# Attention's output product with its weights stationary, and normalisation roots on GpSimd, in a three-layer block on one core

### What does this kernel compute?

```python
def _layernorm(x, axis=-1, eps=1e-05):
    return (x - mean(x)) / sqrt(var(x) + eps)

# attention: 16 heads, 4 key/value heads, D = 64, rotary positions, causal softmax
y = softmax(mask(q @ k.T / sqrt(D))) @ v
return y.reshape(B, T, H * D) @ Wo

# experts: 64 of them, 8 groups, best 4 groups, best 8 experts, 64 slots each
scores = sigmoid(tokens @ router_w)
...                       # groups by their best score, top 8 of what is left
prior = cumsum(onehot) - onehot        # the slot of a token in its expert
expert_out = (silu(dispatch @ gate_w) * (dispatch @ up_w)) @ down_w
output = scatter_add(weight * expert_out) + shared_expert(tokens)

x = x + 0.5 * ffn(_layernorm(x))
x = x + attention(_layernorm(x))
x = x + 0.5 * ffn(_layernorm(x))
```

### What does the change do?

The output product of a pair is one matmul with `wo` as the stationary operand, whose result is transposed; once a batch VectorE copies the sum, TensorE turns it back through bank 2, and VectorE adds it to x. GpSimd takes the inverse roots of the layer norms with a power of -0.5. The first layer norm goes by groups of four tiles, and GpSimd normalises the fourth tile of each. Scores, choices and markings go by groups of four tiles; those of the last expert layer's first groups, and the normalisation of its first twelve tiles, are placed into attention's last batch and tail. Sigmoid's table is loaded by an activation of one element ahead of its use. The shared expert's products and the slot ranges are placed later, and the last chunk's one-hot product goes part by part. Casts and clears of constants go to GpSimd.

```diff
+        LOGITS_AT = (((4, 0), (5, 0), (6, 0), (7, 0)), ((2, 0), (3, 0), (5, 0), (4, 0)))
...
-        LN_TILES = ([range(TILES)], [range(TPB), range(TPB, TILES)], [range(12), range(12, TILES)])
-        PARTS_BEFORE = (0, 1, 3)
-        LN_BANK = ((0, 1, 2, 3), (5, 6, 7, 7), (0, 1, 2, 3))
+        LN_TILES = ([range(4 * g, 4 * g + 4) for g in range(4)], [range(TPB), range(TPB, TILES)], [range(12), range(12, TILES)])
+        PARTS_BEFORE = (0, 4, 6)
+        LN_BANK = ((0, 1, 2, 3), (5, 6, 7, 7), (2, 1, 0, 1))
...
-        BODY = ("q2", "kv0", "kv1", "q3", "kT0", "q0", "kT1", "q1")
+        BODY = ("q2", "kv0", "kv1", "q3", "oT", "kT0", "q0", "kT1", "q1")
+        LAST = ("q2", "q3", "oT")
 
         def use(b, name, last=False):
 
             if isinstance(b, int) and b < 0:
                 return PROLOGUE.index(name)
-            return b * len(BODY) + (len(PROLOGUE) + (("q2", "q3") if last else BODY).index(name))
+            missing = 0 if isinstance(b, int) and b == 0 and BODY.index(name) < BODY.index("oT") else 1
+            return b * len(BODY) + (len(PROLOGUE) - missing + (LAST if last else BODY).index(name))
...
+            def inverse_root(ln, part):
+
+                tiles = LN_TILES[ln][part]
+                q = slice(tiles[0], tiles[-1] + 1)
+                pool.wait_ge(s_var, PARTS_BEFORE[ln] + part + 1)
+                nc.gpsimd.tensor_scalar(std[:, q], meanvar[:, q, 1], EPS, None, ALU.add).then_inc(s_eps, 1)
+                pool.wait_ge(s_eps, PARTS_BEFORE[ln] + part + 1)
+                nc.gpsimd.tensor_tensor(rstd[:, q], std[:, q], minus_half[:, :].to_broadcast([P, len(tiles)]), ALU.pow)                    .then_inc(s_rstd, 1)
...
                 widen(b, 4)
+                if last:
+                    inverse_root(2, 0)
                 widen(b, 5)
...
+            nc.gpsimd.memset(minus_half[:, :], -0.5)
+            for g in range(4):
+                inverse_root(0, g)
+                pool.wait_ge(s_rstd, g + 1)
+                i = 4 * g + 3
+                nc.gpsimd.tensor_scalar(xn[:, i, :], x[:, i, :], meanvar[:, i, 0:1], rstd[:, i:i + 1],
+                                        ALU.subtract, ALU.mult).then_inc(s_xn_pool, 1)
...
             gather(0)
+            inverse_root(1, 0)
+            inverse_root(1, 1)
...
             widen(B, -1)
+            inverse_root(2, 1)
             gather(1)
...
+            def router(n, g):
+
+                pe.wait_ge(s_xnT, 8 * n + g + 1)
+                to, at = LOGITS_AT[n][g]
+                for i in range(4 * g, 4 * g + 4):
+                    last = mm(bank[to][:, at + i % 4 * E:at + (i % 4 + 1) * E], xnT[:, i * P:(i + 1) * P],
+                              w_router[:, :], start=True, stop=True)
+                last.then_inc(s_rt, 1)
+
+            def shared_gate_up(r):
+
+                for w, o in ((w_sg, 0), (w_su, 2)):
+                    for half in range(2):
+                        last = mm(bank[r + o][half * I:(half + 1) * I, :], w[:, :],
+                                  xnT[:, (2 * r + half) * 512:(2 * r + half + 1) * 512], start=True, stop=True)
+                last.then_inc(s_sgu, 1)
+
             def ffn(n):
                 ln = 2 * n
 
-                def router(g):
-
-                    pe.wait_ge(s_xnT, 4 * ln + g + 1)
-                    for i in range(4 * g, 4 * g + 4):
-                        last = mm(bank[4 + i // 8][:, (i % 8) * E:(i % 8 + 1) * E], xnT[:, i * P:(i + 1) * P],
-                                  w_router[:, :], start=True, stop=True)
-                    if g % 2:
-                        last.then_inc(s_rt, 1)
-
                 if n == 0:
                     pe.wait_ge(s_wr, 16)
-                if n == 0:
-                    ln_transposes(ln, 0)
                     for g in range(4):
-                        if g < 3:
-                            ln_transposes(ln, g + 1)
-                        router(g)
+                        ln_transposes(ln, g)
+                        router(n, g)
+                    pe.wait_ge(s_ws, 64)
+                    shared_gate_up(0)
                 else:
-                    for g in range(3):
-                        router(g)
                     ln_transposes(ln, 3)
-                    router(3)
-
-                if n == 0:
-                    pe.wait_ge(s_ws, 64)
-                for r in range(2):
-                    for w, o in ((w_sg, 0), (w_su, 2)):
-                        for half in range(2):
-                            last = mm(bank[r + o][half * I:(half + 1) * I, :], w[:, :],
-                                      xnT[:, (2 * r + half) * 512:(2 * r + half + 1) * 512], start=True, stop=True)
-                    last.then_inc(s_sgu, 1)
+                    router(n, 3)
+                    shared_gate_up(0)
+                shared_gate_up(1)
...
+                    if 1 <= c < 5:
+                        shared_down(c - 1)
...
+                def near_combine_last():
+
+                    c = CH - 1
+                    for part, ready in ((0, s_hi), (1, s_mid), (2, s_yw)):
+                        pe.wait_ge(ready, CH * (n + 1))
+                        if part == 0:
+                            pe.wait_ge(s_noh, CH * (n + 1))
+                        for b, cols in ((0, slice(0, NEAR)), (1, slice(NEAR, FT))):
+                            covering = [q for q in range(4) if WINDOWS[q][0] < cols.stop and WINDOWS[q][1] > cols.start]
+                            for q in covering:
+                                t0, t1 = max(WINDOWS[q][0], cols.start), min(WINDOWS[q][1], cols.stop)
+                                at = W_AT[q] + t0 - WINDOWS[q][0]
+                                last = mm(bank[NEAR_BANK[b]][:, t0 - cols.start:t1 - cols.start],
+                                          yw[:, 4 * c + q, part, :], near_onehot[:, c % 2, at:at + t1 - t0],
+                                          start=False, stop=(q == covering[-1] and part == 2), skip_group_check=True)
+                            if part == 2:
+                                last.then_inc(s_nsum, 1)
...
-                    wait(pe, s_oadd, b)
+                    wait(pe, s_ocopy, b)
+                mm(bank[7][:, 0:T], wo[:, q, :], yT[:, q, :], start=(q == 0), stop=(q == PAIR - 1)).then_inc(s_o, 1)
+
+            def o_transposes(b, to=2):
+
+                wait(pe, s_ocopy, b)
                 for j in range(TPB):
-                    last = mm(bank[7][:, j * C:(j + 1) * C], yT[:, q, j * P:(j + 1) * P], wo[:, q, :],
-                              start=(q == 0 and j == 0), stop=(q == PAIR - 1 and j == TPB - 1),
-                              skip_group_check=True)
-                last.then_inc(s_o, 1)
+                    last = nc.tensor.transpose(bank[to][:, j * C:(j + 1) * C], oT[:, j * P:(j + 1) * P], ident)
+                return last
...
+                    if p == 3 and not first:
+                        wait(pe, s_pcopy, use(b, "oT", last))
+                        o_transposes(b).then_inc(s_proj, 1)
                     if p >= 3 or not first:
                         o_proj(b, p - 3)
+                    if last and p == PAIR - 1:
+                        pe.wait_ge(s_pcopy, use(b, "oT", last) + 1)
+                        ln_transposes(2, 0)
...
-                    ln_transposes(2, p)
+                    if p == 0:
+                        pe.wait_ge(s_max, B * H)
+                        router(1, 0)
+                        ln_transposes(2, 1)
+                    if p == 1:
+                        router(1, 1)
+                        ln_transposes(2, 2)
+                        pe.wait_ge(s_pt, B * H)
+                        router(1, 2)
+                pe.wait_ge(s_y, B * PAIR)
+                o_transposes(B, 6).then_inc(s_otr, 1)
...
-            def root(ln, part):
-
-                tiles = LN_TILES[ln][part]
-                q = slice(tiles[0], tiles[-1] + 1)
-                act.wait_ge(s_var, PARTS_BEFORE[ln] + part + 1)
-                nc.scalar.activation(std[:, q], std[:, q], ACT.Sqrt).then_inc(s_std, 1)
...
+            def score(n, g):
+
+                act.wait_ge(s_rt, 4 * n + g + 1)
+                to, at = LOGITS_AT[n][g]
+                nc.scalar.activation(scores[:, 4 * g:4 * g + 4, :], bank[to][:, at:at + 4 * E], ACT.Sigmoid)                    .then_inc(s_sc, 1)
+
+            def mark(n, r):
+
+                act.wait_ge(s_marked, 4 * n + r + 1)
+                q = slice(4 * r, 4 * r + 4)
+                nc.scalar.activation(sel[:, :, q].rearrange("p e i -> p i e"), left[:, q, :], ACT.Relu,
+                                     scale=-1.0).then_inc(s_sel, 1)
+
+            def load_table(k, function):
+
+                nc.scalar.activation(table_here[:, k:k + 1], ident[0:1, 0:1], function)
...
-                root(2 * n, n)
-                for g in range(3 * n, 3):
-                    copy_xnT(2 * n, g)
-                for r in range(2):
-                    if r == 1:
```

(223 more changed lines are left out.)

32 lines of the change are left out of this document (11 added, 21 removed).

### What does the profiler show before the change?

How to read it: one execution, slowest core, us unless ns; L and a number is a source line. 1 busy time by engine, 2 the same in 40 slices (tenths; PEclk the granted TensorE clock), 3 DMA queues, 4 the chain that set the end, 5 groups by cost and what they waited for, 6 DMA issues and landing times.

```text
span 499.4 us, 11752 instructions
## 1 busy us (share of the span) xinstructions
PE 416.1 (83%) x3536; PEld 300.0 (60%) x3536; DVE 342.5 (69%) x1517; ACT 310.8 (62%) x1013; POOL 189.4 (38%) x245
## 2 busy tenths in 40 slices
PE   0946789964799999997999979999999683678994
PEld 0825567742477676774776756777766462556772
DVE  4797588877766676754766646667677379758873
ACT  1456545431788788875887857888878554654541
POOL 2002777003353633622626335337332000277700
PEclk9985599997899999997999999999999977559998
DMA  8952222001001011011011110111111020222202
GB/s 258 416 178 60 78 74 75 15 3 43 23 22 44 23 43 44 23 45 24 21 38 26 43 24 22 42 28 37 32 33 24 1 84 1 60 78 77 78 11 86
DMA packets 24080, 29.18 MB, mean 58 GB/s; under 512 B 7888, under 2 KB 18256, under 8 KB 23760
## 3 DMA queue, kind: packets, MB, share of 16 engines
q1 hardware_dynamic: 20800, 21.41, 14.9%
q0 software_dynamic: 3072, 6.30, 4.7%
q10 hardware_dynamic: 144, 0.76, 0.5%
HBM read 15.87 MB, written 4.19 MB: 40 GB/s over the span
## 4 chain that ended last, share of the span: by engine, by line
PE 59%; DVE 11%; issue 10%; ACT 8%; POOL 7%; DMA 3%; SPq 0%; ACTq 0%; DVEq 0%; POOLq 0%
PE bank L706 9%; PE bank L728 9%; PE bank L598 5%; POOL bufB L370 5%; PE bank L697 5%; PE bank L694 5%; PE bank L740 4%; PE bank L679 4%; PE bank L649 3%; PE bank L715 2%; PE bank L582 2%; PE bank L556 2%; PE bank L492 2%; DMA x<-x_dram 1%; PE bank L543 1%
## 5 line engine op out<-in xcount | busy, mean ns | idle before, releaser
L370 POOL DMA_INDIRECT bufB<-gather_table,token_u x64 | 65.1, 1018 | 95.8 <-DVE token_u L1115 76.9
L927 ACT COPY bufB<-bank 128x384 f32<-128x384 f32 x128 | 61.4, 480 | 49.0 <-PE bank L706 41.4
L404 POOL TENSOR_TENSOR inv_wide<-rinv,const 128x256 f32<-128x256 f32 x64 | 47.2, 738 | 81.6 <-DVE rinv L1331 81.6
L706 PE MATMUL bank<-const,bufC 128*128 128x128 f32 x384 | 69.1, 289 | 0.5 <-ACT bufC L920 0.5
L1343 DVE TENSOR_TENSOR bufB<-bank,bufB 128x256 f32<-128x256 f32 x64 | 27.1, 424 | 57.3 <-ACT bufB L933 57.3
L920 ACT ACTIVATE bufC<-bufB,nmax 128x256 f32<-128x256 f32 x128 | 64.1, 501 | 0.0
L706 PEld LDWEIGHTS bank<-const,bufC 128*128 128x128 f32 x384 | 41.9, 142 | 36.0 <-issue 31.5
L918 ACT ACTIVATE bufC<-bufB,nmax 128x128 f32<-128x128 f32 x128 | 52.3, 408 | 8.2 <-DVE nmax L1353 8.1
L395 POOL TENSOR_TENSOR bufA<-bufA,const 128x512 f32<-128x512 f32 x32 | 37.6, 1177 | 50.2 <-DMA bufA<-bufA 50.2
L1353 DVE CUSTOM_DVE_ANT_0 bufB<-bank,const 128x256 f32<-128x256 f32 x128 | 53.6, 419 | 0.0
L1350 DVE CUSTOM_DVE_ANT_0 bufB<-bank,const 128x128 f32<-128x128 f32 x128 | 35.9, 280 | 9.7 <-issue 7.6
(11 more groups left out here) (163 smaller groups left out, 906.4 us busy)
## 6 DMA issues: line engine op xcount, KB each, us to landing
bufA<-bufA SPq DMA_DIRECT2D x128, 64.0 KB, 2.0
w_gu<-gate_up_dram SPq DMA_DIRECT2D x1, 4096.0 KB, 12.8
w_down<-down_dram SPq DMA_DIRECT2D x1, 2048.0 KB, 17.1
gather_table<-xn SPq DMA_DIRECT2D x2, 1024.0 KB, 10.5
x<-x_dram SPq DMA_DIRECT2D x4, 256.0 KB, 6.3
gather_table<-wdense SPq DMA_DIRECT2D x2, 512.0 KB, 4.0
bufB<-gather_table,token_u POOLq DMA_INDIRECT x64, 2.7
const<-shape_constants_dram ACTq DMA_DIRECT2D x1, 747.0 KB, 5.1
```

Of the source, the lines that this page charges most:

```text
L370: nc.gpsimd.indirect_dma_start(out=rows[:, j, :], out_offset=None, in_=table, in_offset=bass.IndirectOffsetOnAxis(ap=token_u[:, j:j + 1], ...
L706: last = nc.tensor.transpose(bank[4 + h % 2][:, t * P:(t + 1) * P], pr[:, h % 4, t * P:(t + 1) * P], ident)
L927: nc.scalar.copy(pT[:, h % 4, :], bank[4 + h % 2][:, 0:3 * P]).then_inc(s_pt, 1)
```

### How long did it take before?

| what | value |
|---|---|
| time, median of 3 | 500.32 us (499.0 to 500.65) |
| time of the profiled execution | 501.31 us |
| its span | 499.4 us |
| granted TensorE clock, mean | 0.908 |
| busy PE / DVE / ACT / POOL | 83% / 69% / 62% / 38% |
| chain that ended last: PE / DVE / issue / ACT / POOL | 59% / 11% / 10% / 8% / 7% |

### What happened to the run time?

New time over old: 1.0094, so slower.

The changed kernel takes 505.09 us (median of 4, 503.94 to 505.62) against 500.49 us of the kernel before in the same comparison: a ratio of 1.0094, interval 1.0064 to 1.0124. The profiled execution took 503.94 us, with a span of 501.9 us and a mean granted clock of 0.901. The forecast was 479 us. The two traces show less of the loss than the medians: their executions took 501.31 us before and 503.94 us after, 2.6 us apart instead of 4.6.

What follows compares the result with a forecast made beforehand. TensorE was taken to set attention's pace, with 59% of the span on the chain that ended last. Savings of 3.5 + 7 + 7.5 + 2.5 + 1 = 21.5 us gave 479 us, between 468 and 489.

Steps and rivals of the forecast that it cites:

- Slot preparation: In the expert layers, ahead of the gathers: shorter preparation of the slots gives 1 us.
- The work moved into attention's tail: Before the second expert layer: half of 14.2 us of choosing moves into VectorE's waits, part refills the tail; 7.5 us saved.
- The transposed product: Attention's output products: 0.52 instead of 0.61 us each, 6 us saved, less 2.5 us for turning back; net 3.5 us.
- The start: Before the first expert layer: with groups of four tiles, choosing begins at about 13.5 instead of 20.6 us; 7 us saved.
- The split near product: Last near product, 2.00 us, in both expert layers: two of three parts run before the last arrives; 2.5 us saved.
- The rival named in the prediction: Attention's shared bank holds TensorE 2 to 3 us a batch, GpSimd's power 3 us a group; 502 us, slower 0.05.

### Why was the prediction wrong?

The forecast was 479 us, a sum of five savings worth 21.5 us; measured were 505.09 us, 4.6 us more than before. The main cause is that two pieces of work were put into TensorE's queue where other work stood behind them: the shared expert's down products, between the products that prepare the slots, and a router product (the logits of four tiles for the second expert layer), ahead of attention's last output product. With the down products of the first expert layer back in their old places, together with the VectorE product that feeds them, and the router product behind the last output product, the kernel took 494.78 us, 0.9910 (0.9882 to 0.9937) of the kernel before, where the changed kernel stands at 1.0094 (1.0064 to 1.0124). That is still 15.8 us above the forecast, because each of the five savings was also sized too high.

- **Slot preparation, forecast 1 us saved.** This step failed with its sign. The prediction saw the shorter slot ranges and took the move of the shared expert's down products for free. Before, they filled TensorE's waits ahead of the prefix sums and while VectorE built the slot ranges. After, four of them, 2.07 us each at the lower clock, stand between the eight chunks of slots that TensorE prepares one after another: the granted clock there was 0.50, the 1.2 GHz level. A chunk that ScalarE had paced at 1.39 us took 2.65 us. Moving these products alone, in the kernel before, made it 504.58 us, a ratio of 1.0091 (1.0056 to 1.0126); putting the first layer's back in the changed kernel took 3.5 us off its median.

- **The work moved into attention's tail, forecast 7.5 us saved.** The step that failed is the place on TensorE that was taken as free. The mechanism, choosing experts in VectorE's waits, worked: from attention's last addition to x to the end of the last marking of chosen experts it took 16.6 us (407.60 to 424.17) instead of 20.7 (403.68 to 424.42), 4.2 us less, if not 7.5. But as much was lost ahead of that addition: from the last batch's first key/value projection to the product behind the second layer's prefix sums it took 90.73 us (335.05 to 425.78) instead of 90.80 (335.44 to 426.24). The prediction asked only whether VectorE had room and not what the new router product would wait for on TensorE. It was issued ahead of the last output product and waited 4.13 us, for a copy on ScalarE that stood behind a marking, which waited for VectorE. So the output product, whose operand was ready at 400.09 us, started at 405.12, and the last addition to x came at 407.60 instead of 403.68. With the router product behind it the output product started 0.06 us after its operand, that whole stretch took 86.81 us (332.95 to 419.76), 4.0 us less than before, and the kernel 498.29 us, 0.9958 (0.9933 to 0.9983) of the kernel before. The Trainium skill says in "TensorE: Matmul & The Clock Gate", in Part 2 on what happens when a matmul is issued, that matmuls stay in program order and only weight loads are pulled ahead; the trace agrees, with the 5.03 us that a ready product stood there.

- **The transposed product, forecast 3.5 us saved.** The term was mis-sized: it measured nothing. The prediction compared the busy time of a product, 0.61 us, with half the busy time of a query projection, two products of 256 columns, 0.52 us. But half of a pipelined pair is not the time of one product alone. From its start to the next instruction a product takes 0.54 us before and 0.53 us after, and the weight load that fell away had run behind the matmuls: in one product before, the loads stand from 173.85 to 174.38 us and the matmuls from 173.96 to 174.57. The same section of the Trainium skill says that the next weights load while the present matmul runs, and the trace agrees: one load less gave 0.01 us. The two transposes take 0.22 us once a batch. Alone, in the kernel before, the product in transposed form took 500.88 us, a ratio of 1.0003 (0.9980 to 1.0026).

- **The start, forecast 7 us saved.** Right in direction, 2.6 us in size (the product behind the first layer's prefix sums started at 36.52 instead of 39.11 us). The root left ScalarE, but GpSimd takes 0.23 us for the addition, 1.04 us for the power and 0.87 us for its tile, one after another, and so a group of four tiles came every 2.3 us. The first scores were there at 14.51 us, not 12, but VectorE had to normalise all four groups first, and waited for each: it did its casts at 16.81 us and began to choose at 17.44, not 13.5.

- **The split near product, forecast 2.5 us saved.** Mis-sized. The last one-hot product of an expert layer sums outputs that come in three parts, the low part last. In the second layer the copy of that sum follows the end of the low part by 1.64 us (493.80 to 495.44) instead of 2.07 us before (490.31 to 492.38), 0.4 us less: the product waited for the one-hots of the last windows until 493.10 us, 0.7 us ahead of the low part's end, so the earlier parts had little time to run in. In the first layer it is 0.4 us as well (1.64 instead of 2.08 us). No run took this split by itself.

- **The rival named in the prediction**, a turned result that holds TensorE 2 to 3 us a batch and a power on GpSimd of 3 us a group, 502 us together, came near the measured time by luck. The power takes 1.04 us for four columns, not 3, and 2.29 us for twelve. With the transposed product alone in the kernel before, a batch took 0.13 us more (32.21 instead of 32.08), so no wait of 2 to 3 us a batch was there. A slower end came, but from neither place that the prediction looked at.

What is left open: with both orders changed the kernel is 10.3 us faster than the changed kernel by the medians, and 9.2 us by the ratios to the kernels before that ran with each, which is more than the two stretches gave back in the traces, 2.8 and 3.9 us. Some 2.2 us of the rest lie in the second expert layer: it took 67.46 and 67.47 us in the traces of the two kernels with the router product behind the output product and 69.66 and 69.74 us in those of the two with it ahead, where TensorE's clock rose later, one trace for each kernel. Why the clock rose later was not separated. The second expert layer's shared products were not put back in the changed kernel; in the kernel before, putting them into the loop made that layer 2.96 us longer.

### What carries over to other kernels?

Work that is moved into another engine's idle time has two prices: its own duration in the queue where it lands, at the clock of that stage, and the wait of its inputs, which everything behind it in that queue then shares. Before such a move, read which engine paces the stretch and by how much (here 0.70 us a chunk), and ask what stands behind the moved instruction that is already ready. A saving read from busy times of pipelined matmuls should be checked by start-to-start times: the weight load that already ran behind a matmul gave 0.01 us here when it went.

### What did the runs show of the hardware that was not expected?

GpSimd's power with an exponent of -0.5 took 1.04 us on 128x4 and 2.29 us on 128x12, 1.25 us more for eight columns more: an estimate from the two is 0.4 us and 0.16 us for each column. The line of the larger one, timeline of the changed kernel in attention's last batch:

```profile
384.11 2.29 POOL L394 TENSOR_TENSOR rstd<-std,minus_half 128x12 f32<-128x12 f32 x1
```

One program does not have its clock back at one time. The first expert layer is the same code in the changed kernel and in the kernel with the router product moved; windows of the two, with the granted clock as the third figure from the right:

```profile
61.00:64.00 3.00, 3.00 (x44) 2.58 (x44) 1.70 (x6) 0.79 (x3) 2.08 (x4) 0.50 0.26 72
64.00:67.00 3.00, 2.76 (x36) 2.00 (x28) 1.64 (x4) 1.10 (x2) 2.39 (x3) 0.83 0.30 86
```

```profile
61.00:64.00 3.00, 3.00 (x57) 2.26 (x55) 2.75 (x11) 1.03 (x3) 2.21 (x3) 1.00 0.28 71
64.00:67.00 3.00, 1.67 (x20) 1.19 (x20) 2.64 (x7) 2.20 (x5) 2.39 (x3) 1.00 0.33 95
```

The first was still at 1.2 GHz from 61 to 64 us, with TensorE busy for the whole of it, where the second was at 2.4 GHz, and that layer took 69.73 us from base product to near sum in the first and 67.42 us in the second. So a difference of 2 us between two single traces of such a stage is not yet an effect of a change; the conclusions here rest on comparisons of medians.
